# A fused cross-attention and quantised feed-forward layer on one core: another order of the drain, of the weight searches and bias steps, and three variances on ScalarE

## The chip, the cores and the metric

One core of a Trainium2 chip. The metric is the device time of one launch in microseconds, as a median over runs. The engines are TensorE (PE; PEld its weight loads), VectorE (DVE), ScalarE (ACT), GpSimd (POOL) and SyncE (SP); SP and ACT issue DMAs.

## The reference

x is 16 x 128 x 256, the context 16 x 128 x 64. All in float32:

```python
x = x + xattn(layernorm(x), ctx, ctx, Wc, bc)   # 16 heads of 16, in 4 groups that share keys and values
x = x + ffn(layernorm(x), W1, b1, W2, b2, s_act1, s_act2)

# xattn: probs = softmax(q k^T / 4); out = (probs v) @ Wc.T + bc; keys and values are both the context
# ffn, 256 -> 1024 -> 256, everything fake-quantised to 4 bits:
sw1, sw2 = max|W1| / 7, max|W2| / 7
x_q  = clip(round(x / s1), -8, 7) * s1;    W1_q = clip(round(W1 / sw1), -8, 7) * sw1
h    = x_q @ W1_q.T + round(b1 / (s1*sw1)) * s1*sw1
h_q  = clip(round(relu(h) / s2), 0, 15) * s2
out  = h_q @ W2_q.T + round(b2 / (s2*sw2)) * s2*sw2
```

## The kernel before

A batch is a tile of 128 rows by 256. The program is written as one queue for each engine, with semaphores between them. It runs in 16 periods, p = 0 to 15, and a drain behind them; several batches are in flight in a period.

**Attention.** In period p, TensorE computes the scores of batch p (`maxima`, to find row maxima) and those of batch p-2 again in transposed form, the row maxima included (`exponents`). `scores(p, 0)` and `scores(p, 1)` each write half of P_S: exponents first and then maxima, except in (2, 0). VectorE reduces the maxima to NMAX (`row_max(p, 0)` and `row_max(p, 1)`, L525) and transposes them to NMT; SP copies NMT's rows into QT by four small DMAs (L314), where `exponents(p+2)` needs them. From batch 8 on SP also copies half of QT (`shift`, L274), and it stores finished batches (L318), all in one queue. ScalarE takes the exponentials (`exps`, L662). TensorE's `attend(p-3)` (L888) multiplies by the values, VectorE divides and transposes (`divide`, L548 to L558), TensorE projects (`project`, L901), and VectorE adds X1, which already holds x + bc (`add_x`, L537), with BN statistics (L539) and their aggregation (`aggr2`, L543).

**Second norm.** GpSimd, in its period p, does batch p-4: `rstd2` (L411 to L414), `norm2` (L425), `round2` (L431, L434). Its period also holds the first norm's roots and Q (L356, L358, L352, L365), the additions x + bc (L459, ADDS), the weights' integers (`w_int`, L420, by SCALE), the bias steps (`biases`, L375 to L392, nine steps, each waiting for the one before, by BIAS) and `add_correction` (L404).

**Feed-forward.** Batches are grouped as 0-3, 4-7, 8-11, 12-13, 14-15. `turn(n)` transposes a group's rounded rows (L915), ScalarE's `turned` copies them to YT (L691), `hidden(i)` is the matmul for group i // 8 and hidden tile i % 8 (L935), `relu(i)` (L700) follows on ScalarE and `quantise` (L567) on VectorE, which fills HM. `output(i, k)` (L945) adds tile i to batch k's output; `whole(k)` is all eight of a batch, `quarters(k, c)` two of them, `part(i)` one each for batches 14 and 15. `result(k)` (L573) on VectorE scales it and adds X1.

**Scales.** `abs_max` (L497, by SEARCH) finds the largest weights in eight chunks. Out of them VectorE makes the scales, the last of these the reciprocal in `one_over_scales` (L513) at the end of period 5, for which the first bias step waits. `total` (L519, tile TOT) at the end of VectorE's period 9 needs the bias steps of b2.

The drain's order is written out by hand: exponents 14, attention 13, turn 2, hidden 16, output 4, projection 13, hidden 17, exponents 15, attention 14, and so on.

## Time and profile before

| | |
|---|---|
| median of 3 runs | 139.67 us (139.22 to 139.83) |
| the profiled execution | 139.96 us |
| its span, first to last instruction | 138.2 us |
| TensorE, VectorE busy | 123.0 us, 112.1 us |
| GpSimd, ScalarE busy | 94.8 us, 88.3 us |
| granted TensorE clock | 1.00 throughout |

Busy is the time in which an engine executes. Matmuls overlap in the pipeline, so a busy TensorE isn't one at its peak. The median of the runs is the time to compare; the trace is of one execution.

### The profile page before, as it was taken

Reading aid. Unit: us, or ns where it says so; the run is one execution under the profiler, and the core shown is the slowest. Engines: PE = TensorE matmul, PEld = TensorE weight load, DVE = VectorE, ACT = ScalarE, POOL = GpSimd, SP = SyncE. Lnnn points to the kernel's source line nnn. Section 1 sums busy time; section 2 is a strip of 40 time slices with the busy share of each in tenths; the row PEclk is TensorE's granted clock in tenths of the full one; section 3 lists DMA queues with packets and bytes.
Section 4 is the critical chain, followed back from the end, with each engine's and each line's share of the span. In section 5 each row is a group of like instructions: output and inputs, shape, how many; then the busy total and the mean of one; then the engine's idle time right before and its main releaser. Section 6 shows DMA issues by size and latency. Waiting matters only on the chain.

```text
span 138.2 us, 3231 instructions
## 1 busy us (share of the span) xinstructions
PE 123.0 (89%) x1028; PEld 72.2 (52%) x1028; DVE 112.1 (81%) x229; ACT 88.3 (64%) x156; POOL 94.8 (69%) x198
## 2 busy tenths in 40 slices
PE   7999789979988898998996999999996999979680
PEld 2477354737556474535462764737442544667460
DVE  4478869999999998889799998999998488873353
ACT  4143476848697977778493485656777586557660
POOL 3569665779988889888898989855648392891000
PEclk9999999999999999999999999999999999999999
DMA  4897965443314040000000001010101101121213
GB/s 105 243 262 264 304 169 218 101 79 103 87 69 132 28 152 12 14 7 15 11 10 14 17 7 55 13 51 7 53 14 49 44 0 38 40 78 40 76 38 114
DMA packets 9888, 10.82 MB, mean 78 GB/s; under 512 B 3728, under 2 KB 7568, under 8 KB 9872
## 3 DMA queue, kind: packets, MB, share of 16 engines
q1 hardware_dynamic: 7692, 8.13, 19.6%
q10 hardware_dynamic: 2180, 2.50, 6.2%
q8 instruction: 8, 0.13, 0.4%
q14 instruction: 8, 0.07, 0.2%
HBM read 7.87 MB, written 2.10 MB: 72 GB/s over the span
## 4 chain that ended last, share of the span: by engine, by line
PE 36%; DVE 23%; POOL 20%; issue 10%; ACT 4%; DMA 2%; SPq 1%; DVEq 1%; POOLq 1%; ACTq 0%
DVE NMAX L525 11%; PE P_S L822 6%; PE P_PJ L901 4%; PE P_AT L888 4%; PE P_PJ L984 3%; PE P_H L935 3%; PE P_AT L945 3%; PE P_S L945 3%; PE P_S L810 2%; POOL YA L425 2%; DVE AS L548 2%; PE P_S L816 2%; DMA QT<-NMT 2%; POOL X L459 2%; PE P_QT L935 2%
## 5 line engine op out<-in xcount | busy, mean ns | idle before, releaser
L662 ACT ACTIVATE PR<-P_S 128x1024 f32<-128x1024 f32 x32 | 32.7, 1021 | 17.4 <-PE P_S L822 17.3
L525 DVE TENSOR_REDUCE NMAX<-P_S 128x8 f32<-128x1024 f32 x32 | 38.8, 1212 | 4.9 <-PE P_S L810 3.4
L822 PE MATMUL P_S<-QT,KT 32*128 32x512 f32 x128 | 33.8, 636 | 5.1 <-DVE NMAX L525 4.1
L700 ACT ACTIVATE HF<-P_H,B,SC 128x512 f32<-128x512 f32 (+1 forms) x24 | 17.0, 707 | 11.1 <-PE P_H L935 9.4
L567 DVE TENSOR_SCALAR HM<-HF 128x1024 f32<-128x1024 f32 (+2 forms) x22 | 11.8, 545 | 9.0 <-ACT HF L700 5.1
L810 PE MATMUL P_S<-KT,QT 32*128 32x128 f32 x256 | 18.6, 282 | 0.2 <-ACT QT L668 0.2
L822 PEld LDWEIGHTS P_S<-QT,KT 32*128 32x128 f32 x128 | 9.4, 183 | 17.5 <-issue 16.4
L816 PE MATMUL P_S<-KP,QT 32*128 32x256 f32 x128 | 18.1, 400 | 0.0
L901 PE MATMUL P_PJ<-WCT,ONT 128*128 128x256 f32 x64 | 17.2, 392 | 0.7 <-DVE ONT L558 0.5
L888 PE MATMUL P_AT<-PR,V 128*32 128x512 f32 x128 | 17.0, 604 | 0.3 <-ACT HF L700 0.3
L810 PEld LDWEIGHTS P_S<-KT,QT 32*128 32x128 f32 x256 | 15.7, 186 | 2.6 <-issue 1.6
L411 POOL TENSOR_SCALAR VE<-MV,SC 128x1 f32<-128x1 f32 x16 | 6.5, 406 | 11.6 <-DVE MV L543 10.6
L935 PE MATMUL P_H<-YT,W1T 128*128 128x512 bf16 (+1 forms) x48 | 12.6, 345 | 1.8 <-ACT YT L691 1.2
L901 PEld LDWEIGHTS P_PJ<-WCT,ONT 128*128 128x128 f32 x64 | 10.9, 190 | 3.8 <-DVE ONT L558 2.7
L700 ACT ACTIVATE HF<-P_QT,B,SC 128x256 f32<-128x256 f32 (+1 forms) x15 | 9.9, 660 | 3.4 <-PE P_QT L935 2.9
L548 DVE STREAM_TRANSPOSE AS<-P_AT 128x512 f32<-128x512 f32 x16 | 11.3, 708 | 0.7 <-PE P_AT L888 0.7
L404 POOL TENSOR_TENSOR X<-X,COR 128x256 f32<-128x256 f32 x16 | 11.4, 729 | 0.1
L816 PEld LDWEIGHTS P_S<-KP,QT 32*128 32x128 f32 x128 | 11.0, 184 | 0.7
L459 POOL TENSOR_TENSOR X<-X,BC 128x256 f32<-128x256 f32 x16 | 11.3, 741 | 0.0
L425 POOL TENSOR_SCALAR YA<-X,NM,RQ 128x256 f32<-128x256 f32 x16 | 10.0, 623 | 1.7
L668 ACT COPY QT<-P_QT 128x512 f32<-128x512 f32 x8 | 4.7, 584 | 8.7 <-PE P_QT L805 8.6
L945 PE MATMUL P_AT<-W2T,HM 128*128 128x256 bf16 x56 | 8.5, 274 | 0.9 <-DVE HM L567 0.9
(105 smaller groups left out, 221.0 us busy)
## 6 DMA issues: line engine op xcount, KB each, us to landing
out_x<-X SPq DMA_DIRECT2D x16, 128.0 KB, 1.8
X<-in_x SPq DMA_DIRECT2D x3, 512.0 KB, 5.0
W1R<-in_w1t ACTq DMA_DIRECT2D x2, 512.0 KB, 7.1
W2R<-in_w2t ACTq DMA_DIRECT2D x2, 512.0 KB, 5.0
KP<-in_kp SPq DMA_DIRECT2D x2, 512.0 KB, 3.8
QT<-NMT SPq DMA_DIRECT2D x63, 2.0 KB
V<-in_v SPq DMA_DIRECT2D x2, 256.0 KB, 4.1
KT<-in_kt SPq DMA_DIRECT2D x1, 512.0 KB, 3.8
```

Of the source, the lines that this page charges most:

```text
L459: pool.tensor_tensor(X1[:, b, :], X[:, b, :], BC[:, :], ALU.add).then_inc(xb_done, 1)
L525: vec.tensor_reduce(NMAX[:, b % 2, 2 * HG * j:2 * HG * (j + 1)].rearrange("p (g h) -> p g h", h=HG), P_S[:, 2 * j:2 * j + 2, :].rearrange( ...
L548: vec.transpose(AS[:, :, :].rearrange("p c e -> p (c e)"), P_AT[:, :]).then_inc(as_done, 1)
L662: sc.activation(PR[:, b % 2, 2 * j:2 * j + 2, :], P_S[:, 2 * j:2 * j + 2, :], ACT.Exp).then_inc(pr_done, 1)
L700: sc.activation(HF[:, i % 4, 0:size(i // NF) * S], h_bank(i), ACT.Relu, bias=B12[:, f:f + 1], scale=SC[:, CH:CH + 1]).then_inc(relu_done, 1)
L810: return mm(P_S[:, g, hh * S:(hh + 1) * S], QT[rows, b % RING, hh, :], KT[rows, b, :], start=True, stop=True, tile_position=(32 * g, 0))
L816: return mm(P_S[:, g, 2 * j * S:2 * (j + 1) * S], QT[rows, b % RING, 2 * j, :], KP[rows, b - PAIRED, :, :].rearrange("p h t -> p (h t)"), ...
L822: return mm(P_S[:, g, :], KT[rows, b, :], QT[rows, b % RING, :, :].rearrange("p h s -> p (h s)"), start=True, stop=True, tile_position=(32 ...
L888: last = mm(P_AT[32 * g:32 * (g + 1), :], V1[:, b, g, :], PR[:, b % 2, g, :], start=True, stop=True, tile_position=(0, 32 * g))
L901: last = mm(P_PJ[:, D:2 * D], ONT[:, b % 2, j, :], WCT[:, j, :], start=(j == 0), stop=(j == DH - 1))
L935: last = mm(h_bank(i), W1T[:, j, f * 128:(f + 1) * 128], YT[:, place, j, at], start=(j == 0), stop=(j == DH - 1))
L945: last = mm(o_bank(k), low_half(HM[:, place, f, a:a + S]), W2T[:, f, :], start=(f == 0), stop=(f == NF - 1))
```

## The change

The drain gets another order on TensorE, VectorE and ScalarE: turn 2 moves into period 15, the last exponents and attentions come ahead of projections and outputs, turn 4 comes behind output 10, and the last four batches' outputs are interleaved otherwise. In period 2, five searches (was three) stand between the two reductions; in (3, 0) the maxima come before the exponents. The bias steps are two chains: b1's eight in period 5 ahead of the weights' integers, b2's seven in periods 8 and 9. The integers of three weight chunks move one period later, four of the additions x + bc move from period 4 to 2 and 3, and the last four corrections to the end. For batches 0, 1 and 2 the second norm's sum is an accumulator of VectorE's addition, and its variance a ScalarE square with an accumulator (`squares2`).

```diff
+        SUMMED = (0, 1, 2)
+
         CORRECT = {10: range(0, 2), 11: range(2, 5), 12: range(5, 9), 13: (9,)}
-        CORRECT.update({p: (p - 4,) for p in range(14, NB + 4)})
-        BIAS = {6: range(0, 4), 7: range(4, 9)}
-        ADDS = {1: range(0, 4), 2: range(4, 8), 3: range(8, 12), 4: range(12, 16)}
+        CORRECT.update({14: (10,), 15: (11,), NB + 3: range(12, NB)})
+
+        WHOLE = {5: [(0, 0), (0, 1), (0, 2)], 6: [(0, 3)], 7: [(1, 0), (1, 1)], 8: [(1, 2), (1, 3)]}
+        BIAS1 = {5: range(0, 8)}
+        BIAS2 = {8: range(0, 3), 9: range(3, 7)}
+        ADDS = {1: range(0, 4), 2: range(4, 10), 3: range(10, 16)}
...
-            def biases(steps):
-
-                B, T, B1, B2 = B12[:, :], TB[:, :], B12[:, 0:NF], B12[:, NF:]
+            def biases(n, steps, B, T, done):
+
                 for k in steps:
                     if k == 0:
                         pool.wait_ge(bias_in, 32)
                         pool.wait_ge(scales, 5)
-                        pool.tensor_tensor(B1, B1, SC[:, RSS:RSS + 1].to_broadcast(list(B1.shape)), ALU.mult).then_inc(bias_steps, 1)
+                        pool.tensor_tensor(B, B, SC[:, RSS + n:RSS + n + 1].to_broadcast(list(B.shape)), ALU.mult).then_inc(done, 1)
                     if k == 1:
-                        pool.tensor_tensor(B2, B2, SC[:, RSS + 1:RSS + 2].to_broadcast(list(B2.shape)), ALU.mult).then_inc(bias_steps, 1)
+                        pool.tensor_scalar(T, B, IMAX, -IMAX, ALU.min, ALU.max).then_inc(done, 1)
                     if k == 2:
-                        pool.tensor_scalar(T, B, IMAX, -IMAX, ALU.min, ALU.max).then_inc(bias_steps, 1)
+                        pool.tensor_tensor(B, B, T, ALU.subtract).then_inc(done, 1)
                     if k == 3:
-                        pool.tensor_tensor(B, B, T, ALU.subtract).then_inc(bias_steps, 1)
+                        pool.tensor_scalar(T, T, MAGIC, 1.0, ALU.add, ALU.mult).then_inc(done, 1)
                     if k == 4:
-                        pool.tensor_scalar(T, T, MAGIC, 1.0, ALU.add, ALU.mult).then_inc(bias_steps, 1)
+                        pool.tensor_scalar(T, T, -MAGIC, 1.0, ALU.add, ALU.mult).then_inc(done, 1)
                     if k == 5:
-                        pool.tensor_scalar(T, T, -MAGIC, 1.0, ALU.add, ALU.mult).then_inc(bias_steps, 1)
+                        pool.tensor_tensor(B, B, T, ALU.add).then_inc(done, 1)
                     if k == 6:
-                        pool.tensor_tensor(B, B, T, ALU.add).then_inc(bias_steps, 1)
+                        pool.tensor_scalar(B, B, 2.0 ** 31, -2.0 ** 31, ALU.min, ALU.max).then_inc(done, 1)
                     if k == 7:
-                        pool.tensor_scalar(B, B, 2.0 ** 31, -2.0 ** 31, ALU.min, ALU.max).then_inc(bias_steps, 1)
-                    if k == 8:
                         pool.wait_ge(ch_done, 1)
-                        pool.tensor_tensor(B1, B1, SC[:, CH:CH + 1].to_broadcast(list(B1.shape)), ALU.mult).then_inc(bias_steps, 1)
-                    pool.wait_ge(bias_steps, k + 1)
+                        pool.tensor_tensor(B, B, SC[:, CH:CH + 1].to_broadcast(list(B.shape)), ALU.mult).then_inc(done, 1)
+                    pool.wait_ge(done, k + 1)
...
+                if b in SUMMED:
+                    pool.wait_ge(var2_done, b + 1)
+                else:
+                    pool.wait_ge(mv2_done, b + 1 - len(SUMMED))
                 if b == 0:
                     pool.wait_ge(square_ready, 1)
                 pool.tensor_scalar(VE2[:, b:b + 1], MV2[:, b, 1:2], EPS, SC[:, S1SQ:S1SQ + 1], ALU.add, ALU.mult).then_inc(ve2_done, 1)
-                pool.tensor_scalar(NM2[:, b:b + 1], MV2[:, b, 0:1], -1.0, 0.0, ALU.mult, ALU.add).then_inc(nm2_done, 1)
...
+                biases(0, BIAS1.get(p, ()), B12[:, 0:NF], TB[:, 0:NF], bias1_steps)
+                for w, c in WHOLE.get(p, ()):
                     w_int(w, c)
-                biases(BIAS.get(p, ()))
+                biases(1, BIAS2.get(p, ()), B12[:, NF:], TB[:, NF:], bias2_steps)
...
-                dve.wait_ge(bias_steps, 8)
+                dve.wait_ge(bias2_steps, 7)
...
             def add_x(b):
                 dve.wait_ge(proj_done, b + 1)
                 dve.wait_ge(xb_done, b + 1)
+                if b in SUMMED:
+                    vec.scalar_tensor_tensor(out=X1[:, b, :], in0=P_PJ[:, D:2 * D], scalar=1.0, in1=X1[:, b, :], op0=ALU.mult,
+                                             op1=ALU.add, accum_out=SUM2[:, b:b + 1]).then_inc(x1_done, 1)
+                    dve.wait_ge(x1_done, b + 1)
+                    vec.tensor_scalar(NMS2[:, b:b + 1], SUM2[:, b:b + 1], -1.0 / (16 * D), 1.0, ALU.mult, ALU.mult).then_inc(nms2_done, 1)
+                    return
                 vec.tensor_tensor(X1[:, b, :], P_PJ[:, D:2 * D], X1[:, b, :], ALU.add).then_inc(x1_done, 1)
                 dve.wait_ge(x1_done, b + 1)
                 vec.bn_stats(ST2[:, b, :], X1[:, b, :]).then_inc(st2_done, 1)
 
             def aggr2(b):
-                dve.wait_ge(st2_done, b + 1)
+                if b in SUMMED:
+                    return
+                dve.wait_ge(st2_done, b + 1 - len(SUMMED))
                 vec.bn_aggr(MV2[:, b, :], ST2[:, b, :]).then_inc(mv2_done, 1)
...
                 if p == 2:
-                    for w, c in SEARCH[p][:3]:
+                    for w, c in SEARCH[p][:5]:
                         abs_max(w, c)
...
             quantise(14)
             divide(13)
             result(4)
+            quantise(16)
+            divide(14)
             add_x(13)
             aggr2(13)
-            quantise(16)
-
-            divide(14)
-            result(5)
             quantise(18)
+            divide(15)
             add_x(14)
             aggr2(14)
-
-            divide(15)
             quantise(20)
-            result(6)
+            result(5)
             add_x(15)
             aggr2(15)
             quantise(22)
+            result(6)
             result(7)
             for k in (8, 9, 10, 11):
                 quantise(2 * k + 8)
                 result(k)
             quantise(32)
+            result(12)
             quantise(34)
-            result(12)
-            for i in range(36, NG * NF):
-                quantise(i, 1)
+            quantise(36)
             result(13)
+            quantise(38, 1)
+            quantise(39, 1)
             result(14)
             result(15)
...
+            def squares2(b):
+
+                act.wait_ge(nms2_done, b + 1)
+                sc.activation(JUNK[:, 4 + b % 2, :], X1[:, b, :], ACT.Square, bias=NMS2[:, b:b + 1], scale=1.0 / 16,
+                              accum_out=MV2[:, b, 1:2]).then_inc(var2_done, 1)
...
+                if p - 4 in SUMMED:
+                    squares2(p - 4)
...
+                if p == NB - 1:
+                    turned(2)
                 for i in HID[p][1]:
                     relu(i)
 
             exps(14, 1)
-            turned(2)
             exps(14, 0)
             relu(16)
             relu(17)
-
             exps(15, 1)
-            relu(18)
             exps(15, 0)
-            relu(19)
-            relu(20)
-
+            for i in range(18, 24):
+                relu(i)
             turned(3)
-            for i in range(21, 28):
+            for i in range(24, 30):
                 relu(i)
             turned(4)
-            for i in range(28, NG * NF):
+            for i in range(30, NG * NF):
                 relu(i)
...
-                if (p, j) == (2, 0):
+                if j == 0 and p in (2, 3):
...
+                if n == 2:
+
+                    pe.wait_ge(relu_done, 15)
...
-                if c == 0:
+                if c == 0 and k < 14:
                     pe.wait_ge(pr_done, 2 * NB)
                     pe.wait_ge(res_done, k - 2)
+                if c == 0 and k == 14:
+
+                    pe.wait_ge(as_done, NB)
+                    pe.wait_ge(res_done, 6)
+                if c == 0 and k == 15:
+
+                    pe.wait_ge(x1_done, NB)
                 for f in (2 * c, 2 * c + 1):
                     output(group(k) * NF + f, k)
-
-            def part(i):
-
-                if i % NF == 0:
-                    pe.wait_ge(as_done, NB)
-                    pe.wait_ge(x1_done, NB)
-                    pe.wait_ge(res_done, 6)
-                output(i, 14)
-                output(i, 15)
...
+                if p == NB - 1:
+                    turn(2)
...
             last_exponents(14)
             attend(13, 4)
-            turn(2)
             hidden(16)
+            hidden(17)
             whole(4, 14)
-            project(13)
-            hidden(17)
-
             last_exponents(15)
             attend(14, 5)
             hidden(18)
             hidden(19)
-            whole(5, 15)
+            project(13)
+            hidden(20)
+            attend(15, 5)
+            hidden(21)
             project(14)
-            hidden(20)
-
-            attend(15, 6)
+            hidden(22)
+            hidden(23)
+            whole(5, 16)
+            project(15)
+            whole(6, 0)
             turn(3)
-            hidden(21)
-            whole(6, 0)
-            hidden(22)
-            project(15)
-            hidden(23)
             whole(7, 0)
             for k in (8, 9):
                 hidden(2 * k + 8)
                 hidden(2 * k + 9)
                 whole(k, 0)
+            hidden(28)
+            hidden(29)
+            whole(10, 0)
             turn(4)
-            for k in (10, 11):
-                hidden(2 * k + 8)
-                hidden(2 * k + 9)
-                whole(k, 0)
+            hidden(30)
+            hidden(31)
+            whole(11, 0)
             hidden(32)
             hidden(33)
+
+            quarters(12, 0)
+            quarters(12, 1)
             hidden(34)
-            part(32)
-
-            quarters(12, 0)
+            quarters(12, 2)
             hidden(35)
-            part(33)
-            quarters(12, 1)
-            quarters(12, 2)
             quarters(12, 3)
-            for i in range(36, NG * NF):
-                hidden(i)
-                part(i - 2)
-                quarters(13, i - 36)
-            part(NG * NF - 2)
-            part(NG * NF - 1)
+            hidden(36)
+            quarters(13, 0)
+            hidden(37)
+            quarters(13, 1)
+            quarters(14, 0)
+            hidden(38)
+            quarters(13, 2)
+            hidden(39)
+            quarters(13, 3)
+            quarters(14, 1)
+            quarters(15, 0)
+            quarters(14, 2)
+            quarters(15, 1)
+            quarters(15, 2)
+            quarters(14, 3)
+            quarters(15, 3)
```

## Rows read from the trace of the kernel before

**Rows 1.** Busy time by stage (columns: stretch, length, busy us, instructions)

```profile
98.10:138.20 40.10, 32.83 (x242) 18.95 (x234) 26.48 (x60) 24.78 (x36) 17.83 (x35) 1.00 0.15 49
```

**Rows 2.** Timeline of VectorE, periods 2 and 3 (start, length, instruction, [idle before])

```profile
16.11 1.86 DVE L497 TENSOR_REDUCE AMX<-W1R 128x1 f32<-128x512 f32 x3
19.20 1.22 DVE L525 TENSOR_REDUCE NMAX<-P_S 128x8 f32<-128x1024 f32 x1 [1.23 <-PE P_S L810]
...
22.34 1.21 DVE L525 TENSOR_REDUCE NMAX<-P_S 128x8 f32<-128x1024 f32 x1
23.47 0.70 DVE L548 STREAM_TRANSPOSE AS<-P_AT 128x512 f32<-128x512 f32 x1
```

**Rows 3.** Timeline of TensorE, periods 2 and 3

```profile
15.66 1.13 PE L822 MATMUL P_S<-QT,KT 32*128 32x512 f32 x4 [0.74 <-DMA QT<-NMT]
...
21.79 1.07 PE L888 MATMUL P_AT<-PR,V 128*32 128x512 f32 x8
```

**Rows 4.** Timeline of VectorE, second norm of batch 0, and period 6

```profile
26.69 0.42 DVE L537 TENSOR_TENSOR X<-P_PJ,X 128x256 f32<-128x256 f32 x1
...
27.71 1.25 DVE L497 TENSOR_REDUCE AMX<-W2R 128x1 f32<-128x512 f32 x2
...
40.81 1.22 DVE L525 TENSOR_REDUCE NMAX<-P_S 128x8 f32<-128x1024 f32 x1 [0.21 <-PE P_S L810]
```

**Rows 5.** Timeline of GpSimd, periods 4 to 9

```profile
32.97 2.79 POOL L459 TENSOR_TENSOR X<-X,BC 128x256 f32<-128x256 f32 x4
...
40.45 1.99 POOL L420 TENSOR_SCALAR W1T<-W1R 128x512 bf16<-128x512 f32 x3
42.42 0.56 POOL L365 TENSOR_SCALAR Q<-X,NM,RS 128x256 f32<-128x256 f32 x1
...
47.85 0.20 POOL L375 TENSOR_TENSOR B<-B,SC 128x8 f32<-128x8 f32 x1
...
50.40 0.56 POOL L365 TENSOR_SCALAR Q<-X,NM,RS 128x256 f32<-128x256 f32 x1
...
54.89 0.58 POOL L383 TENSOR_SCALAR TB<-TB 128x264 f32<-128x264 f32 x1
...
57.66 0.19 POOL L356 TENSOR_SCALAR VE<-SSQ 128x2 f32<-128x2 f32 x1
...
66.55 0.19 POOL L352 TENSOR_SCALAR NM<-SUM 128x2 f32<-128x2 f32 x1
```

**Rows 6.** Timeline of VectorE, ends of periods 5 and 9

```profile
40.47 0.13 DVE L513 RECIPROCAL SC<-SC 128x2 f32<-128x2 f32 x1
...
65.78 0.42 DVE L519 SCALAR_TENSOR_TENSOR TOT<-P_PJ,B 128x256 f32<-128x256 f32 x1
66.94 1.23 DVE L525 TENSOR_REDUCE NMAX<-P_S 128x8 f32<-128x1024 f32 x1 [0.73 <-PE P_S L816]
```

**Rows 7.** Landing of the shift DMAs (L274), then the timeline of the drain

```profile
DMA to landing us min/median/max: 1.8/1.9/3.1
...
105.54 1.68 SPq L314 DMA_DIRECT2D QT<-NMT  x3
...
106.66 0.60 PE L935 MATMUL P_H<-YT,W1T 128*128 128x512 bf16 x2 [1.21 <-ACT YT L691]
...
109.36 1.14 PE L822 MATMUL P_S<-QT,KT 32*128 32x512 f32 x8
...
120.47 0.38 PE L935 MATMUL P_H<-YT,W1T 128*128 128x256 bf16 x2
...
124.08 0.40 PE L915 MATMUL P_S<-IDB,YR 128*128 128x128 bf16 x4 [0.78 <-POOL YR L434]
...
127.35 0.38 PE L935 MATMUL P_H<-YT,W1T 128*128 128x256 bf16 x2
...
130.31 0.56 ACT L700 ACTIVATE HF<-P_QT,B,SC 128x256 f32<-128x256 f32 x1 [0.85 <-PE P_QT L935]
...
135.30 0.47 DVE L573 SCALAR_TENSOR_TENSOR X<-P_PJ,SC,X 128x256 f32<-128x256 f32 x1
```

More of the change, by code:

```diff
@@ L75, in xattn_ffn @@
         SSQ1 = sb("SSQ1", [S, NB], f32)
-        JUNK = sb("JUNK", [S, 4, D], bf16)
+        JUNK = sb("JUNK", [S, 6, D], bf16)
         VE1 = sb("VE1", [S, NB], f32)
@@ L84, in xattn_ffn @@
         RQ2 = sb("RQ2", [S, NB], f32)
+        SUM2 = sb("SUM2", [S, NB], f32)
+        NMS2 = sb("NMS2", [S, NB], f32)
         HALF = sb("HALF", [S, NB], f32)
@@ L151, in xattn_ffn @@
         proj_done, x1_done = sem("proj_done"), sem("x1_done")
-        st2_done, mv2_done, ve2_done, nm2_done, rq2_done = (sem(n) for n in ("st2_done", "mv2_done", "ve2_done", "nm2_done", "rq2_done"))
+        nms2_done, var2_done, st2_done, mv2_done, ve2_done, nm2_done, rq2_done = (sem(n) for n in ("nms2_done", "var2_done", "st2_done", "mv2_done", "ve2_done", "nm2_done", "rq2_done"))
         square_ready = sem("square_ready")
@@ L161, in xattn_ffn @@
         scales, wm_done, wq_done, warm_done = sem("scales"), sem("wm_done"), sem("wq_done"), sem("warm_done")
-        cs_done, tot_done, cor_done, bias_steps = sem("cs_done"), sem("tot_done"), sem("cor_done"), sem("bias_steps")
+        cs_done, tot_done, cor_done = sem("cs_done"), sem("tot_done"), sem("cor_done")
+        bias1_steps, bias2_steps = sem("bias1_steps"), sem("bias2_steps")
         ones_ready, amx_zeroed = sem("ones_ready"), sem("amx_zeroed")
@@ L411, in rstd2 @@
                 pool.tensor_scalar(VE2[:, b:b + 1], MV2[:, b, 1:2], EPS, SC[:, S1SQ:S1SQ + 1], ALU.add, ALU.mult).then_inc(ve2_done, 1)
-                pool.tensor_scalar(NM2[:, b:b + 1], MV2[:, b, 0:1], -1.0, 0.0, ALU.mult, ALU.add).then_inc(nm2_done, 1)
+                if b in SUMMED:
+                    pool.tensor_scalar(NM2[:, b:b + 1], NMS2[:, b:b + 1], 16.0, 0.0, ALU.mult, ALU.add).then_inc(nm2_done, 1)
+                else:
+                    pool.tensor_scalar(NM2[:, b:b + 1], MV2[:, b, 0:1], -1.0, 0.0, ALU.mult, ALU.add).then_inc(nm2_done, 1)
                 pool.wait_ge(ve2_done, b + 1)
@@ L459, in _ @@
                     pool.tensor_tensor(X1[:, b, :], X[:, b, :], BC[:, :], ALU.add).then_inc(xb_done, 1)
-                for w, c in SCALE.get(p, ()):
+                biases(0, BIAS1.get(p, ()), B12[:, 0:NF], TB[:, 0:NF], bias1_steps)
+                for w, c in WHOLE.get(p, ()):
                     w_int(w, c)
-                biases(BIAS.get(p, ()))
+                biases(1, BIAS2.get(p, ()), B12[:, NF:], TB[:, NF:], bias2_steps)
                 if p == 10:
@@ L541, in aggr2 @@
             def aggr2(b):
-                dve.wait_ge(st2_done, b + 1)
+                if b in SUMMED:
+                    return
+                dve.wait_ge(st2_done, b + 1 - len(SUMMED))
                 vec.bn_aggr(MV2[:, b, :], ST2[:, b, :]).then_inc(mv2_done, 1)
@@ L610, in _ @@
                     quantise(LAST_PAIR[p])
-                for w, c in SEARCH.get(p, ())[3 if p == 2 else 0:]:
+                for w, c in SEARCH.get(p, ())[5 if p == 2 else 0:]:
                     abs_max(w, c)
@@ L697, in relu @@
                 if i == 0:
-                    act.wait_ge(bias_steps, 9)
+                    act.wait_ge(bias1_steps, 8)
                 wait(act, hm_done, i - 3)
```

1 line of the change is left out of this document (removed).

## Prediction

> **What bounds the kernel now.** I read four views. First the table of stages: from the last search (98.1 us) to the end TensorE is busy 32.83 of 40.1 us and no other engine comes near [rows 1]. That is the drain, where the sixteen periods are over and the last batches and the feed-forward network remain; its idle gaps are what a new order can win. Second, the order of time on VectorE, period by period: a period is two reductions NMAX (I write max(p,0) and max(p,1)) with a divide between them, and between periods 2 and 6 VectorE is nearly never idle [rows 2, 4]. Third, GpSimd's order of time: from 28 to 90 us it has no gap, and the reader should see that it lags: its period 9 ends at 66.55, when VectorE is ready for max(10,0) [rows 5, 6]. Fourth, the drain's rows with the DMA queue's own [rows 7].
>
> **Searches and the swapped scores of period 3.** Eight searches stay eight, 0.62 us each (1.86 for three). Two more go ahead of max(2,1), where VectorE sat 1.23 us idle: 16.11 + 5 x 0.62 = 19.21 against 19.20, so they cost nothing there, if W2's first half has landed by 18.6, when the fifth begins. max(3,0) stood at 22.34 because three searches were in front of it [rows 2]; VectorE would now be ready at 21.3. The same edit has TensorE do the period's maxima before its exponents. The four exponent passes alone take 1.13; interleaved with the maxima, all of it was done 1.37 after max(2,1) ended (20.42 to 21.79) [rows 2, 3]. In sequence it is 1.16 (maxima, the same count of passes, estimated equal to the 1.13) plus 1.13 from about 20.45 (the last reduction ended at 20.42), so max(3,0) can start at 21.65, but the attention product of batch 0 starts at 22.65 instead of 21.79, and the divide, at 23.47 before, at 23.75 [rows 2, 3]. The 1.24 us taken off VectorE thus turn into +0.3. Bounds: -0.4 (sequence costs nothing) to +0.5.
>
> **Second norm of batches 0 to 2.** On VectorE an addition, BN statistics and an aggregation give way to an addition with an accumulator and one 128x1 operation. Addition to next search is 1.02 (26.69 to 27.71) [rows 4]; I take 0.65 for the new pair: -0.35. Bound: 0 to -0.5. The Trainium skill (VectorE: DVE Perf Modes, section on two Vector instructions with no wait between them) counts an operation with accumulator output as two instructions; by that the gain would be nearer -0.15, and no row of VectorE shows it here. It counts only in period 3, where searches make VectorE late; in period 6 VectorE was already 0.21 idle before max(6,0), waiting for TensorE [rows 4], so what comes free there becomes idle time. ScalarE does the three squares while it waits for exponents: nothing. If that cover were gone it would be 0.5 each. So max(4,0) moves by +0.3 - 0.35, about -0.1.
>
> **GpSimd and the biases.** Four additions (2.79) leave period 4 for periods 2 and 3, where GpSimd waits anyway [rows 5]: nothing there, -2.8 later. But that gain is lost at once. The b1 steps now stand ahead of the integer weights of period 5 and need the reciprocal that VectorE wrote at 40.47 [rows 6]; it moves to about 40.1, done 40.2, and GpSimd, which reached this point at 40.45 and could now be there by 39.4, waits for it [rows 5]. From 40.2: eight 8-column steps of 0.28 (the first step's 0.20 and an allowance of 0.08 for the wait of each for the one before) 2.25, three weight chunks 1.97 (40.45 to 42.42): period 5 ends at 44.4, was 42.42. From there to the end of period 9 it was 24.13 us (42.42 to 66.55), with 5.32 of bias steps in it (47.85 to 50.40 and 54.89 to 57.66) [rows 5]. The new schedule has the same five chunks and norms, without those 5.32 and with seven 256-column steps: 5.32 less two 8-column ones is 4.75, a little narrower and less slowed, 4.5. Bounds 4.0 to 5.0. Period 9 ends at 44.4 + 24.13 - 5.32 + 4.5 = 67.7.
>
> That is where the stall goes. VectorE's TOT, last of its period 9, stood at 65.78 [rows 6]; it now waits for the seventh b2 step, which is GpSimd's last of period 9. VectorE would come there about 0.6 early (0.1 from above, 0.5 as the transposes of period 8 and the first relu no longer wait for GpSimd), and waits until 67.7. Behind it in the queue is max(10,0), on that TensorE's next scores. It was at 66.94, having waited 0.73 for TensorE [rows 6]; TensorE will be ready, so it starts at 67.7 + 0.4 = 68.1: **+1.2** (bounds -0.6 without stall, +1.7). From here the periods hand a shift through unchanged: VectorE and TensorE alternate with next to no idle time.
>
> **The drain**, in times of the trace before, without that shift. Turning batches 8 to 11 inside period 15 covers TensorE's wait of 1.21 for YT ahead of 106.66 [rows 7]. Before, the transposes were done at 105.45 and, 0.55 earlier, attention 13 at 104.9; the transposes, now ahead of it, delay it by 0.2 to 0.55, and hidden 16, 17 and output 4 (1.7) then last to 106.8 or a little more. Now comes the step moved ahead: the exponents of batch 15. Their maxima rows come by the DMA queue: three issues from 105.54 end at 107.22, the last starts about 106.65, and copies of this kind (the shifts) land 1.8 us after their issue starts at the least [rows 7], so 108.5. Before, these exponents ran at 109.36 and the rows were hidden; now TensorE stands 1.7 idle. The Trainium skill (DMA: Bandwidth & Descriptors, on the anatomy of one DMA) gives a fixed cost of about 2.0 us, which would put it at 108.7 and the sum 0.2 higher. Bounds 108.2 to 109.4. From batch 15's exponents to hidden 24 it was 11.11 (109.36 to 120.47) [rows 7]. The new order has the same work there and projection 13 besides (0.87: the rate without a wait), and about 0.6 of waits for divides fall away, as each projection now has an attention or hidden parts ahead of it. 108.5 + 11.11 + 0.87 - 0.6 = 119.85 instead of 120.47: -0.6.
>
> Next the late item is GpSimd: projections 13 and 14 come later than before, 15 earlier, so its norms 14 and 15 run back to back and end about 123.8 instead of 124.05. TensorE no longer waits there (0.78), as hidden 28, 29 and output 10 stand ahead of the transposes, and some 0.2 of ScalarE's turn goes with it: hidden 24 to hidden 32 took 6.88 and takes 5.95, so 125.8 instead of 127.35, another -0.95 [rows 7]. Tail: from 127.35 the last result's start was 7.95 away (135.30), with gaps between ScalarE's relus (0.85 the largest), as output parts of three batches stood before the next hidden part [rows 7]. In the new order the eight relus follow at 0.5 to 0.6 (a start every 0.46 where nothing holds them, taken 0.53), the last quantise is done 5.1 after hidden 32, and three results and the last outputs add 1.1: 6.2, -1.75. Sum -3.3; such a replay leaves out small gaps, I take **-3.0** (bounds -1.5 to -3.8). The stores behind the last result are unchanged.
>
> **Sum.** +1.2 - 3.0 = -1.8. The profiled execution took 139.96 (span 138.2 and 1.76 around it), 0.29 above the median 139.67; the same -1.8 on the median gives 137.9.
>
> **Rivals.**
> (a) No stall at TOT. For it: GpSimd's 24.13 us hold slowed steps, which may fall otherwise, and a b2 step of 256 columns may be cheaper than one of 264. Against: 2.6 us must go, more than both bounds give. Then -0.6 - 3.0: 136.1.
> (b) The drain gives half. Batch 13's addition now stands in VectorE's queue behind divide 14, which waits for the late rows, so GpSimd gets batches 13 to 15 nearly at once; if its three norms end at 125.3 instead of 123.8, transposes and hidden 32 wait 1.5. Against it: between its statistics (117.3 by my replay) and 123.8 two norms of 3.1 fit. Drain -1.5, with +1.2: 139.4.
> (c) Slower. Bias steps: each of the fifteen steps waits for the one before. If one costs 0.17 more than my figure on average, 2.5 more at TOT, all of it on the path: +3.7 - 3.0, 140.4. It decides from 0.12 a step (+1.8), where the kernels are equal. Against it: the rows' 0.28 holds the wait already.
>
> **Chances.** Forecast 0.52, (a) 0.20, (b) 0.16, (c) 0.12. Range: (a) lies at its low end, 136.0; at the top (b) and a part of (c), 139.7. Within 0.5% (0.7 us, what a measurement here tells from no change) lie (b) and edges of the forecast: 0.14; faster 0.74, slower 0.12. The forecast's own range is 136.9 to 139.0.
>
> **What would show it.** max(3,0) near 21.7 and the divide behind it near 23.8; the reciprocal at 40.1 with GpSimd's first b1 step right behind; TOT near 67.7 with VectorE idle about 2.5 before it, released by GpSimd, and max(10,0) at 68.1; in the drain an idle TensorE of 1 to 2 us released by the rows' DMA ahead of batch 15's exponents; from hidden 32 to the last result's start 6.2 instead of 7.95, with no gap of the relus over 0.4. Wrong if TOT doesn't wait (then 136), or if TensorE waits over 1 us for GpSimd's last norms.

## The result and the profile after

The kernel after takes 136.00 us (median of 4 runs, 134.78 to 136.35) beside 139.44 for the kernel before on the same chip (139.08 to 139.83): a ratio of 0.9731, 95% interval 0.9697 to 0.9765. On the 139.67 of before that is 135.9, so 3.75 us are gone where 1.8 were forecast, and the time lies just under the range of 136.0 to 139.7. The profiled execution of after took 136.32 with a span of 134.5, at full TensorE clock. Some executions of these kernels run slower at a lower TensorE clock, whatever the edit: medians and comparisons leave them out. In the profiles of all these kernels, whatever the edit, max(2,0) starts between 14.38 and 15.09; it is ahead of every edit, and here it was 14.97 before and 14.44 after. These 0.53 are no effect of the change, so I compare distances from it.

VectorE after, period 3 (start, length, instruction, [idle before, and what ended it]); it answers to [rows 2, 4].

```profile
18.55 1.21 DVE L538 TENSOR_REDUCE NMAX<-P_S 128x8 f32<-128x1024 f32 x1
19.80 0.21 DVE L545 STREAM_TRANSPOSE NMT<-NMAX 128x32 f32<-128x32 f32 x1
19.93 0.65 DVE L510 TENSOR_REDUCE AMX<-W2R 128x1 f32<-128x512 f32 x1
20.73 1.22 DVE L538 TENSOR_REDUCE NMAX<-P_S 128x8 f32<-128x1024 f32 x1 [0.15 <-PE P_S L836]
22.27 0.72 DVE L569 STREAM_TRANSPOSE AS<-P_AT 128x512 f32<-128x512 f32 x1 [0.32 <-PE P_AT L914]
...
23.32 0.67 DVE L573 TENSOR_TENSOR ON<-AS,RSUM 128x256 f32<-128x256 f32 x1
...
25.75 0.42 DVE L551 SCALAR_TENSOR_TENSOR X<-P_PJ,X 128x256 f32<-128x256 f32 x1
26.09 0.08 DVE L551 DVE_READ_ACCUMULATOR X<-P_PJ,X 128x1 f32 x1
26.21 0.15 DVE L554 TENSOR_SCALAR NMS<-SUM 128x1 f32<-128x1 f32 x1
26.28 1.27 DVE L510 TENSOR_REDUCE AMX<-W2R 128x1 f32<-128x512 f32 x2
```

One search is left ahead of max(3,0). From the end of max(2,1) (19.76) to the divide (22.27) it takes 2.51, before 3.05 (20.42 to 23.47). The multiplication ON of that divide takes 0.67, where the kernel before took 0.42. From the second addition to the next search it takes 0.53 instead of 1.02. The accumulator is read by an instruction of its own, as the rule quoted from the Trainium skill (VectorE: DVE Perf Modes, the section on two Vector instructions with no wait between them) has it, but that costs 0.08, and the gain is 0.49 where that reading made 0.15.

TensorE after, the same stretch, beside [rows 3].

```profile
19.52 0.82 PE L836 MATMUL P_S<-KT,QT 32*128 32x128 f32 x10 [0.24 <-ACT QT L688]
20.08 0.70 PE L848 MATMUL P_S<-QT,KT 32*128 32x512 f32 x2
20.18 0.50 PE L836 MATMUL P_S<-KT,QT 32*128 32x128 f32 x6
20.62 0.59 PE L848 MATMUL P_S<-QT,KT 32*128 32x512 f32 x2
21.14 1.07 PE L914 MATMUL P_AT<-PR,V 128*32 128x512 f32 x8
```

Maxima (L836) come first, as the edit says, but the exponents (L848) begin at 20.08, while maxima still run. (They could not begin before max(2,1) ended, at 19.76, as they write where it reads.) Both are done in 1.62 (19.52 to 21.14), not in 1.16 + 1.13 = 2.29. TensorE before, the same passes:

```profile
20.57 0.70 PE L822 MATMUL P_S<-QT,KT 32*128 32x512 f32 x2 [0.39 <-DVE NMAX L525]
20.70 0.60 PE L810 MATMUL P_S<-KT,QT 32*128 32x128 f32 x6
...
21.14 0.72 PE L810 MATMUL P_S<-KT,QT 32*128 32x128 f32 x9
```

There the exponents stand ahead of the maxima in TensorE's queue, one group behind the other as well, and the two groups still ran at once: all was done in 1.22 (20.57 to 21.79). The attention product starts 1.37 after the end of max(2,1) before, and 1.38 after it now.

GpSimd after, first the b1 steps of period 5, then the end of period 9; beside [rows 5].

```profile
39.01 0.20 POOL L383 TENSOR_TENSOR B<-B,SC 128x8 f32<-128x8 f32 x1 [0.76 <-DVE SC L526]
39.30 0.19 POOL L385 TENSOR_SCALAR TB<-B 128x8 f32<-128x8 f32 x1
...
41.30 1.96 POOL L432 TENSOR_SCALAR W1T<-W1R 128x512 bf16<-128x512 f32 x3
43.24 0.55 POOL L374 TENSOR_SCALAR Q<-X,NM,RS 128x256 f32<-128x256 f32 x1
...
64.29 1.04 POOL L393 TENSOR_TENSOR B<-B,TB 128x256 f32<-128x256 f32 x1
65.42 0.40 POOL L395 TENSOR_SCALAR B<-B 128x256 f32<-128x256 f32 x1
65.90 0.19 POOL L361 TENSOR_SCALAR NM<-SUM 128x2 f32<-128x2 f32 x1
```

VectorE after, end of period 9, beside [rows 6].

```profile
65.92 0.42 DVE L532 SCALAR_TENSOR_TENSOR TOT<-P_PJ,B 128x256 f32<-128x256 f32 x1 [1.17 <-POOL B L395]
66.26 1.22 DVE L538 TENSOR_REDUCE NMAX<-P_S 128x8 f32<-128x1024 f32 x1
```

The forecast stall is there: TOT waits 1.17 for GpSimd's last b2 step. But it is half the size forecast (2.5), and max(10,0) lies 51.82 after max(2,0), where before it was 51.97.

SyncE's queue after, last issues of the periods; beside [rows 7].

```profile
97.11 2.31 SPq L323 DMA_DIRECT2D QT<-NMT  x4
99.47 2.58 SPq L283 DMA_DIRECT2D QT<-QT  x4
102.10 0.58 SPq L327 DMA_DIRECT2D out_x<-X  x1
104.97 2.31 SPq L323 DMA_DIRECT2D QT<-NMT  x4
```

The chain of waits after, the pieces in order of time around those issues.

```profile
100.83 0.59 SPq L283
101.42 0.04 issue
101.46 3.44 DMA QT<-QT
104.90 0.02 issue
...
106.76 1.58 DMA QT<-NMT
108.34 0.04 issue
108.38 1.14 PE P_S L848 x8
```

TensorE in the drain after, beside [rows 7].

```profile
105.17 1.05 PE L974 MATMUL P_AT<-W2T,HM 128*128 128x256 bf16 x8
108.38 1.14 PE L848 MATMUL P_S<-QT,KT 32*128 32x512 f32 x8 [2.16 <-DMA QT<-NMT]
...
119.77 0.39 PE L964 MATMUL P_H<-YT,W1T 128*128 128x256 bf16 x2
...
123.82 0.39 PE L944 MATMUL P_S<-IDB,YR 128*128 128x128 bf16 x4
...
125.53 0.38 PE L964 MATMUL P_H<-YT,W1T 128*128 128x256 bf16 x2
```

VectorE's last result starts at 131.72 (135.30 before). Batch 15's exponents wait 2.16 for their rows, and the chain says why: the last copy of shift(15) landed 3.44 after its issue began, the maxima copies behind it in the queue wait in the program for that landing, and their own landing took 1.58. The transposes of group 4 (123.82) wait no more. The distance from max(15,1) to the span's end fell from 37.06 to 34.13: 2.93 of the 3.7 by which the span fell (the rest is the earlier start and 0.2 on the way).

### The profile page after: what moved, and what is told of

Its sections match the earlier page's. It is cut to its first block, busy times and chain, and to the rows that moved or that the text cites. A ratio compares the mean times of both kernels' runs of the same rounds, so it can differ in the third digit from the quotient of the medians.

```text
span 134.5 us, 3244 instructions
## 1 busy us (share of the span) xinstructions
PE 122.2 (91%) x1028; PEld 71.7 (53%) x1028; DVE 111.2 (83%) x228; ACT 89.4 (66%) x162; POOL 95.1 (71%) x204
## 4 chain that ended last, share of the span: by engine, by line
PE 32%; SPq 17%; POOL 17%; DMA 12%; DVE 12%; issue 7%; ACT 1%; DVEq 1%; POOLq 0%
SPq L323 10%; DMA QT<-QT 9%; SPq L283 7%; DVE NMAX L538 5%; PE P_S L974 5%; PE P_S L836 4%; PE P_S L848 4%; PE P_PJ L927 4%; PE P_PJ L1011 3%; DMA QT<-NMT 3%; PE P_H L964 3%; PE P_QT L964 3%; PE P_AT L914 2%; POOL W1T L432 2%; POOL W2T L432 2%
## 5 line engine op out<-in xcount | busy, mean ns | idle before, releaser
L848 PE MATMUL P_S<-QT,KT 32*128 32x512 f32 x128 | 33.8, 636 | 6.1 <-DVE NMAX L538 3.3
L836 PE MATMUL P_S<-KT,QT 32*128 32x128 f32 x256 | 18.6, 282 | 0.5 <-ACT QT L688 0.5
L848 PEld LDWEIGHTS P_S<-QT,KT 32*128 32x128 f32 x128 | 9.4, 183 | 18.0 <-issue 14.8
L836 PEld LDWEIGHTS P_S<-KT,QT 32*128 32x128 f32 x256 | 15.6, 186 | 3.3 <-issue 1.6
L588 DVE TENSOR_SCALAR HM<-HF 128x1024 f32<-128x1024 f32 (+2 forms) x21 | 12.7, 617 | 4.3 <-ACT HF L726 3.3
L426 POOL TENSOR_TENSOR RQ<-VE,HALF 128x1 f32<-128x1 f32 x16 | 9.2, 576 | 0.2
```

Of the source, the lines that this page charges most:

```text
L588: vec.tensor_scalar(HM[:, place, f:f + n, at], HF[:, i % 4:i % 4 + n, 0:size(k) * S], UMAX, HMAGIC, ALU.min, ALU.add).then_inc(hm_done, n)
L836: return mm(P_S[:, g, hh * S:(hh + 1) * S], QT[rows, b % RING, hh, :], KT[rows, b, :], start=True, stop=True, tile_position=(32 * g, 0))
L848: return mm(P_S[:, g, :], KT[rows, b, :], QT[rows, b % RING, :, :].rearrange("p h s -> p (h s)"), start=True, stop=True, tile_position=(32 ...
```

## The experiments

Times in this section are medians; every ratio is to the kernel before on the same chip, with its 95% interval. Two kernels of this section were not always measured on the same chip, so they are compared by their ratios.

**The two halves.** e1_drain_alone is the kernel before with the new order of the drain, turn 2 in period 15 and the corrections of batches 12 to 15 together:

```diff
-        CORRECT.update({p: (p - 4,) for p in range(14, NB + 4)})
+        CORRECT.update({14: (10,), 15: (11,), NB + 3: range(12, NB)})
...
+                if p == NB - 1:
+                    turn(2)
                 if there(p - 3):
                     project(p - 3)
```

> The kernel before with the new drain alone (its order on TensorE, VectorE and ScalarE, turn 2 in period 15, the corrections of batches 12 to 15 at the end). Theory: the drain gives nearly all; from the start of max(15,1) to the end of the span it took 37.06 before and 34.13 after, so 2.9 less than before: ratio 0.979. Rival 1 (the early part gives half): 1.5 less, ratio 0.989. Rival 2 (the drain's own gain is larger and the new stall at TOT eats of it, as predicted): the same 2.9, but the companion with the early part alone is then slower by 1.2.

e2_early_part_alone is the rest: the kernel after with the drain of before.

> The kernel after with the drain of before: searches, biases, additions, swap of period 3 and the three squares only. Prediction on record: max(10,0) 1.2 later than before, time +1.2 (ratio 1.009), GpSimd holding TOT back. Theory from the trace after: TOT waits, but the early gains of 0.9 at max(4,0) pay for it: time -0.2 to -0.7, ratio 0.995 to 0.999. Rival: the 0.5 us by which the whole trace stood earlier from its first reduction on is part of the change: then -0.7 and more in all rounds.

Measured: the drain alone 135.53, ratio 0.9712 (0.9680 to 0.9744), so -4.0 us; the early part alone 139.78, ratio 0.9996 (0.9974 to 1.0017), so nothing (the prediction had +1.2). The early part alone does have the stall (VectorE of e2, end of period 9):

```profile
66.48 0.42 DVE L532 SCALAR_TENSOR_TENSOR TOT<-P_PJ,B 128x256 f32<-128x256 f32 x1 [1.17 <-POOL B L395]
66.83 1.22 DVE L538 TENSOR_REDUCE NMAX<-P_S 128x8 f32<-128x1024 f32 x1
```

What periods 2 and 3 win (max(4,0) is 13.43 behind max(2,0) instead of 14.05) is given back by the time TOT is done: max(10,0) lies 52.04 behind max(2,0), before 51.97. And e1 has the DMA wait, smaller (TensorE, drain):

```profile
107.61 1.14 PE L819 MATMUL P_S<-QT,KT 32*128 32x512 f32 x8 [1.19 <-DMA QT<-NMT]
```

**The swapped order of period 3.**

```diff
-                if j == 0 and p in (2, 3):
+                if (p, j) == (2, 0):
```

> The kernel after, but exponents first and maxima second in (3, 0), as before. Prediction on record: the swap costs 0.7 at batch 0's divide (AS), so without it max(4,0) comes 0.7 earlier. Theory from the trace after: maxima and exponents overlap in either order, max(3,0) starts up to 0.3 later without the swap, AS within 0.2, and the time is the same within 0.2%.

Measured: 135.75, ratio 0.9712 (0.9681 to 0.9744), the same as after. max(3,0) does come later, 6.79 behind max(2,0) instead of 6.29, but from the end of max(2,1) to the divide it is 2.62 (20.41 to 23.03) instead of 2.51, and the five other runs that have the swap and the searches (e2, e4, e5, e6, e12) give 2.33 to 2.73 for it. The attention product starts 1.37 after that end here and 1.20 to 1.59 in those. TOT waits 1.17 here too. So the swap costs the attention product nothing that shows, and what it wins at max(3,0) does not reach the divide.

**The queue of SyncE.** e4_shift_first issues the shift of the next period ahead of the maxima copies; e11_drain_and_shift_first does the same on e1, so it has nothing of the early part.

```diff
             for p in range(NB):
-                maxima(p)
-                loads(p)
                 if PAIRED <= p + 1 < NB:
                     shift(p + 1)
+                maxima(p)
+                loads(p)
```

> The kernel after with SyncE issuing shift(p+1) ahead of maxima(p) in each period. Theory: in the drain TensorE waits 2.16 us for the maxima rows of batch 15, as SyncE's queue (maxima, shift, landing, store, maxima) takes 6.2 us a period and runs 2 to 3 us late; with the landing hidden behind the maxima the rows come 2 us earlier, the exponents of batch 15 start at about 106.3 instead of 108.4 and the end comes 1.5 to 2.2 earlier (ratio to before 0.958 to 0.963). Rival: GpSimd's norms of batches 13 to 15 are the next wait, and only 0.5 is won (0.970). Rival on the other side: each maxima issue now waits behind a shift that waits for QT, exponents in the periods wait for rows, and the time is longer by over 0.5.

> The kernel before with the new drain and SyncE's shift first; nothing of the early part. The early part alone measured 0.9996. Theory: it gives nothing as long as TOT takes it back, so this equals the kernel after with shift first, 0.967. Rival: with the rows of batch 15 no longer late the early part counts, and this is 0.3 to 0.5% slower (0.970 to 0.972).

Measured: e4 135.10, ratio 0.9667 (0.9639 to 0.9694); e11 134.18, ratio 0.9627 (0.9600 to 0.9653). SyncE and then TensorE of e4:

```profile
96.01 2.59 SPq L283 DMA_DIRECT2D QT<-QT  x4
98.70 2.33 SPq L323 DMA_DIRECT2D QT<-NMT  x4
101.07 0.44 SPq L327 DMA_DIRECT2D out_x<-X  x1
102.62 2.22 SPq L323 DMA_DIRECT2D QT<-NMT  x4
```

```profile
105.95 1.05 PE L974 MATMUL P_AT<-W2T,HM 128*128 128x256 bf16 x8
106.93 1.14 PE L848 MATMUL P_S<-QT,KT 32*128 32x512 f32 x8
```

The last maxima copies are issued at 102.62 instead of 104.97 and the wait is gone. The distance from max(15,1) to the end is 31.84, 2.3 less than after's; by the medians 0.9 is won, as this execution of after had a shift that landed unusually late. In the old order SyncE went round in a ring: maxima copies 2.3, shift 2.6, its landing 1.3 after the last issue ended, for which the next maxima copies wait, 6.2 in all (97.91 to 104.14 in e1). That is all but as long as one of the last periods (6.3), so a late landing is made good by 0.1 a period only. The wait in the drain thus has two parts: the place of the copies in the queue, which e1 has too (1.19), and in after the late landing on top (2.16).

**b2 a period earlier.**

```diff
-        BIAS2 = {8: range(0, 3), 9: range(3, 7)}
+        BIAS2 = {7: range(0, 3), 8: range(3, 7)}
```

> The kernel after with the seven b2 steps one period earlier (three in period 7, four in 8). Theory: GpSimd's b2 chain holds TOT back by 1.17 us and so takes back the 0.7 to 0.9 us that VectorE is ahead from max(4,0) on; without it max(10,0) comes 0.5 to 0.9 earlier against max(2,0) (51.8 after max(2,0) now, 51.1 then) and the time falls by as much, to about 0.967. Rival 1: TensorE is the next wait at max(10,0) (0.73 us before), nothing is won. Rival 2: the steps now delay the integers of W2 for the column sums, and TOT waits for TensorE instead: nothing or a loss.

> SyncE's shift ahead of maxima and the b2 steps one period earlier, both on the kernel after. If the two waits are independent the gains add: 0.6% and 0.5% off 0.9731, 0.962. If the drain is then held by GpSimd's norms or the periods by SyncE's queue, no better than the shift first alone (0.967).

Measured: e5 135.41, ratio 0.9689 (0.9616 to 0.9761); e6, with the queue of e4, 134.62, ratio 0.9620 (0.9579 to 0.9661), the lowest ratio of all, but not apart from e11's. TOT no longer waits (65.33 in e5), and max(10,0) lies 51.51 (e5) and 51.12 (e6) behind max(2,0); it now waits 0.74 for TensorE, as it did before the change. Yet all of it is lost within period 10, which takes 6.52 in after, 6.61 in e11, 7.04 in e5 and 7.53 in e6: max(11,0) lies 58.65 behind max(2,0) in e6, and 58.49 in e11, which has nothing of the early part. VectorE and then GpSimd of e6 there:

```profile
71.33 2.19 DVE L588 TENSOR_SCALAR HM<-HF 128x1024 f32<-128x1024 f32 x2
```

```profile
71.11 1.86 POOL L410 TENSOR_TENSOR X<-X,COR 128x256 f32<-128x256 f32 x2
```

The same two groups in e11:

```profile
71.68 1.28 DVE L567 TENSOR_SCALAR HM<-HF 128x1024 f32<-128x1024 f32 x2
```

```profile
70.16 1.42 POOL L404 TENSOR_TENSOR X<-X,COR 128x256 f32<-128x256 f32 x2
```

In e11, as in after, GpSimd's two correction additions end just before VectorE's two quantise operations begin. In e6 they meet, and both get slower: 2.19 for 1.28, 1.86 for 1.42. e5 meets them by half (additions to 72.46, quantise from 71.91) and takes 1.70. The surplus of the quantise operations, 0.4 and 0.9, is the surplus of the period. One by one, the instructions that meet end in turn. In e6 the first addition ends at 71.83, the first quantise operation at 72.39, the second addition at 72.97, the second quantise operation at 73.52: each 0.55 to 0.58 after the other engine's, though each had started before that. In e5 the one quantise operation that is slowed ends 0.55 after the addition too (73.01 and 72.46). The Trainium skill (SBUF — State Buffer, the section on SBUF's two separate sides) tells of one port pair that a GpSimd instruction and a VectorE instruction of certain kinds (in a two-port mode, or with two inputs in SBUF) lock against each other for a whole instruction; these rows agree with it, as each behaves as if it waited for the other. No run moved the additions by themselves, so this is read from traces, not tried.

**Three checks on e6.** The statistics back to BN statistics in VectorE (`SUMMED = ()`), the swap undone, and three searches ahead instead of five (`SEARCH[p][:3]`).

> Shift first and b2 early on the kernel after (0.962), with BN statistics on VectorE for all sixteen batches again. Here no wait for GpSimd's b2 steps stands at TOT, so a gain of the three squares on ScalarE would show. Prediction on record: 0.35 in period 3 and nothing in periods 4 and 5, so this is 0.3 slower (0.964) and max(4,0) 0.35 later against max(2,0). Rival: the squares save nothing, 0.962.

> Shift first and b2 early on the kernel after (0.962), with exponents ahead of maxima in (3, 0). Prediction on record: the swap costs 0.7 at the divide of batch 0, so this is up to 0.7 faster (0.957). Theory from the traces: maxima and exponents overlap in either order and the swap brings max(3,0) 0.2 to 0.5 earlier, so this is the same or up to 0.4 slower (0.962 to 0.965).

> The same base (0.962) with three searches between the reductions of period 2, as before. If the two searches moved ahead are worth their 1.24 us less the overlap with TensorE, max(3,0) comes 0.7 to 1.2 later against max(2,0) and the time is 0.3 to 0.9 higher (0.964 to 0.968). Rival: max(10,0) is held by TensorE's column sums, which come from GpSimd's and TensorE's chain, and nothing changes (0.962).

Measured: e9 135.79, 0.9724 (0.9696 to 0.9752); e13 134.72, 0.9627 (0.9602 to 0.9652); e14 134.63, 0.9625 (0.9602 to 0.9647). Without stall at TOT the searches and the swap are still worth nothing one can measure. The searches win nothing even at max(4,0), which lies 13.43 behind max(2,0) in e14 and 13.54 in e6: the 0.33 less from the end of max(2,1) to the divide (2.73 for 3.06) is paid for by a max(2,1) that starts 0.19 later and an ON that takes 0.67 for 0.42. The statistics in VectorE cost 1.0%, more than their 0.5 at max(10,0) (51.60 against 51.12), and they leave e9 1.0% behind e11: with the norm as it was, searches, additions and early b2 steps are a loss. Period 10 takes 7.53 in e9 against 6.61 in e11, which puts max(11,0) 0.64 later. The rest could not be placed, as the profile of e9 had TensorE at a mean granted clock of 0.95 between 66 and 102 us.

**The parts of the drain.** e7_drain_turn2_late is e1 with turn 2 behind attention 13, e15_shift_first_turn2_late the same with the rows in time:

```diff
-                if p == NB - 1:
-                    turn(2)
...
             attend(13, 4)
+            turn(2)
             hidden(16)
```

> The kernel before with the new drain, but turn 2 and its copy back behind attention 13 and exponentials 14, as before. By the prediction turn 2 in period 15 covers a wait of 1.21; as TensorE now waits 1.2 to 2.2 us for the rows of batch 15 in any case, this wait falls into that slack: theory 0 to 0.3 slower than the drain alone (ratio 0.971 to 0.974). Rival: it costs the full 1.2 (0.980).

> The kernel before with the new drain and the shift first (0.9627), but turn 2 behind attention 13 as before. With the rows in time nothing covers ScalarE's copy back: theory 1.0 to 1.2 slower, ratio 0.970 to 0.971, as the prediction priced it. Rival: something else covers it (exponentials 14 on ScalarE), 0.963 to 0.965.

Measured: e7 136.11, 0.9726 (0.9651 to 0.9801), not apart from e1; e15 136.23, 0.9752 (0.9728 to 0.9776), beside e11's 0.9627. TensorE of e15:

```profile
106.68 0.38 PE L934 MATMUL P_H<-YT,W1T 128*128 128x512 bf16 x1 [1.43 <-ACT YT L690]
...
108.29 1.14 PE L818 MATMUL P_S<-QT,KT 32*128 32x512 f32 x8
```

As long as the rows are late, one wait takes the place of the other: e7 waits 1.21 for YT and no more for the rows, e1 waits 1.19 for the rows and not for YT, and batch 15's exponents start 7.36 and 7.04 behind max(15,1). With the rows in time (7.36 in e15, 5.78 in e11) turn 2 in period 15 is worth 1.25% (0.9752 against 0.9627), 1.75 us.

e8_drain_old_tail is e1 with the tail as it was: output parts of both last batches behind each hidden part.

```diff
             hidden(33)
+            hidden(34)
+            part(32)
             quarters(12, 0)
+            hidden(35)
+            part(33)
...
+            for i in range(36, NG * NF):
+                hidden(i)
+                part(i - 2)
+                quarters(13, i - 36)
```

> The kernel before with the new drain up to hidden 32, and from there the tail of before. Prediction on record: the new tail gives 1.75 of 3.3. Then this is 1.75 slower than the drain alone (ratio 0.984). Rival: the tail is held by ScalarE's relus in either order, and only 0.5 is lost (0.975).

Measured: 137.66, 0.9840 (0.9780 to 0.9900). The tail is worth 1.28% against e1, about 1.8 us, with an interval of 0.7% either way. The trace is sharper: from hidden 32 to the last result's start it takes 7.94 here (127.00 to 134.94, at full clock), as before (7.95), and 6.18 in e1.

**More load on GpSimd.**

```diff
-        ADDS = {1: range(0, 4), 2: range(4, 10), 3: range(10, 16)}
+        ADDS = {1: range(0, 4), 2: range(4, 8), 3: range(8, 12), 4: range(12, 16)}
```

> The kernel after with four additions x + bc in each of periods 1 to 4, as before. Theory: GpSimd's chain from period 4 to the last b2 step sets max(10,0), so 2.8 us more in period 4, less the 1.2 us that GpSimd waits for ScalarE's squares and 0.8 for the reciprocal, makes TOT and the end 0.8 later: VectorE waits 2 us at TOT instead of 1.17, ratio 0.979. Rival: GpSimd's lag is made good by period 9, nothing changes (0.973).

Measured: 136.87, 0.9805 (0.9768 to 0.9842), +1.0 us on after (136.35 and 136.42 in two runs, 137.31 and 137.41 in two, so the size is rough); in its profile TOT waits 2.53 instead of 1.17, but that is of little weight, as TensorE's granted clock fell to 0.58 between 20 and 30 us there. So load taken off GpSimd ahead of period 9 counts, as the forecast had it. That the early part alone would be a loss without this edit follows if the 1.0 us carries over to it; no run shows it.

**Work for the gap ahead of batch 15's exponents.**

```diff
+            project(13)
             last_exponents(15)
             attend(14, 5)
             hidden(18)
             hidden(19)
-            project(13)
```

> The kernel after with projection 13 ahead of the exponents of batch 15, where TensorE waits for their rows, and VectorE's addition of batch 13 ahead of divide 14. Theory: the projection's 0.87 us fall into the wait of 1.2 to 2.2, so all behind it comes 0.87 earlier, ratio 0.967. Rival: the norm of batch 13 comes 5 us earlier, but TensorE has nothing to turn yet, and the projection only moves the wait: 0.973.

Measured: 136.30, 0.9762 (0.9733 to 0.9791), not better than after. The projection ran in the gap (107.17, exponents at 108.40), but the hidden part that it used to stand before then waits 0.82 for a relu: the gap had been filled by taking cover from another place.

## Why the prediction was half right

The direction and the two stalls that it names were right; two terms of its sum were wrong, both to the slow side, and together they took the time out of the range. The first is the +1.2 at max(10,0): the early part alone (e2) measured nothing. It failed first at the swap of period 3, priced as a sequence of passes that in truth overlap. The second is the drain's -3.0: alone (e1) it measured -4.0.

**Swap of period 3: failed in the price.** Forecast: in sequence, max(3,0) at 21.65, attention at 22.65, +0.3 at the divide. (By its own terms, 20.45 + 1.16 + 1.13, attention comes at 22.74; nothing hangs on the 0.09.) Measured: exponents overlap with the maxima ahead of them. Attention starts 1.37 after the end of max(2,1) in the old order [rows 2, 3] and 1.38 after it in the new one (19.76 to 21.14); e3 and after take the same time. The prediction called the old order interleaved. It is not: the program has the exponents in one piece ahead of the maxima there, and it is the chip that runs the two at once. So [rows 3] showed already that two groups in a row overlap, 1.37 for what would be 2.29 one by one. Nothing of the 0.86 later attention came.

**Searches and second norm: right in kind, low in size.** Counted from max(2,0), max(4,0) moved by -0.88 (14.05 to 13.17), forecast -0.1. That is one execution; e2, e4, e5, e6 and e12, with the same first four periods, have 13.32 to 13.70. Steadier is the stretch from max(2,1) to max(4,0): 9.82 in before, e1, e7, e11 and e15 alike, 9.06 in after, 8.78 to 9.28 in those five. Its pieces in after: the divide follows the end of max(2,1) 0.54 sooner, where +0.3 was forecast, and e3 has 0.43 of it without the swap, so it is the searches; the norm gives 0.49 for 0.35, the same in every run that has it; ON takes 0.25 more, which the forecast had at nothing. It runs beside GpSimd's additions x + bc, and in after and those five runs it takes 0.56 to 0.67. But e14 has the moved additions too, and the kernel before had some beside it, and both took 0.42, so the cause stays open. The condition that W2's first half has landed when the fifth search begins held in after, but not in e2, e5 and e13, where that search waited 0.44, 0.65 and 0.31 for the DMA, and max(2,1) behind it came late. ScalarE's squares (0.50 and a read of 0.19 at 27.95) were hidden, as forecast.

**GpSimd and TOT: mechanism right, +1.2 measured as 0.** The reciprocal and then the b1 steps came first in GpSimd's queue with a wait, as said; the steps have a start every 0.29 (forecast 0.28), and first step to the end of period 5 took 4.23 (forecast 4.2). But the first step ran at 39.01; taking off the 0.53 by which this execution began early, it is 0.66 ahead of the forecast 40.2: the wrongly priced swap and the norm again. From there to the end of period 9 it took 22.66 instead of 23.3: the b2 steps cost 0.61, 0.72, 0.72, 0.40, 0.40, 1.04 and 0.40, 4.29 in all where I took 4.5, and the other work between them took 0.4 less than before. Together that is 1.3 of the 1.35 by which max(10,0) was wrong (+1.2 forecast, -0.15 measured). Rival (a), 136.1, comes nearest in time, but by luck: it said no stall, and the stall was there, 1.17 long, and ate what the early part had won.

**Drain: -3.0 forecast, -4.0 measured alone, -2.9 in the profiled execution of after.** Distances from max(15,1); "replay" is the forecast:

| | before | replay | e1 | after |
|---|---|---|---|---|
| exponents 15 | 8.22 | 7.36 | 7.04 | 8.01 |
| hidden 24 | 19.33 | 18.71 | 18.43 | 19.40 |
| hidden 32 | 26.21 | 24.66 | 24.13 | 25.16 |
| last result | 34.16 | 30.86 | 30.31 | 31.35 |

The gap at the exponents was forecast at 1.7 and is 1.19 in e1, as the last issue started 0.15 sooner after max(15,1) than forecast and landed after less than the 1.8 taken for it (1.62 in e1, 1.58 in after), and TensorE came to the gap at 5.85 behind max(15,1) and not at 5.66. The section on the anatomy of one DMA that the prediction cites from the Trainium skill (DMA: Bandwidth & Descriptors) gives its 2.0 for copies that GpSimd issues; these are SyncE's, and were quicker. Hidden 24 to 32 took 5.70 in e1 and 5.76 in after (forecast 5.95); from there to the last result 6.18 and 6.19 (forecast 6.2, before 7.95). The relus of the tail start every 0.46 to 0.67. The allowance of 0.3 for small gaps found no gap to fill. So the drain's miss in e1 is 0.3 at the exponents, 0.25 from hidden 24 to 32 and the 0.3 of the allowance, 0.85 together; the tail's -1.75 was right (e8). Turn 2, whose wait of 1.21 the forecast names, is worth 1.75 once the rows are in time (e15 against e11) and next to nothing while they are late (e7). Rival (b), norms of GpSimd late in the drain, did not occur: the transposes of group 4 don't wait. Rival (c), slower, did not occur: a b1 step costs 0.29 with its wait, 0.01 over my figure, where it needed 0.12.

**Not foreseen.** That the landing of one shift (3.44 against a median of 1.9) reaches the end through SyncE's ring. It may be what makes executions of this kernel differ (134.78 to 136.35); only one of them has a trace. What the order of SyncE's queue holds back, e4 and e11 show: 0.6% and 0.9%.

## What to carry to other kernels

Before pricing a reordering of two groups of passes as a sequence, look in the old trace for how much of them already overlaps, and in the program for whether they stand interleaved or one behind the other there. When a wait sits in the drain of a kernel, follow it past the DMA to the issuing queue: two entries of SyncE's queue exchanged were worth 0.9% (e11 against e1), all edits of the first ten periods nothing measurable (e2). And a gain on one side of a hand-over only counts after the engine that hands over has been sped up too, and after looking at what the earlier start now collides with.

## What the runs showed of the hardware

- Passes of 32-row matmuls on different row groups and into different halves of P_S overlap although they stand one behind the other in the queue: 16 maxima passes and 4 exponent passes were done in 1.62 (19.52 to 21.14 in after) and in 1.22 in the other order (20.57 to 21.79 in before); the four alone take 1.13.
- SyncE's copies here land after the start of their issue in 1.58 to 1.62 (2 KB, the two that the chains show) and 1.8 to 1.9 as a rule (16 KB), once after 3.44; most issues hold SyncE for 0.52 to 0.64.
- VectorE's 128x1024 quantise pair takes 1.28 when GpSimd's 128x256 additions don't run beside it and 1.69 to 2.19 when they do; the additions slow down from 1.42 to 1.86 for two. Instructions that meet end 0.55 to 0.58 after each other.
- Reading the accumulator of a VectorE addition costs 0.08, of a ScalarE activation 0.19.
